# A two-layer relational graph network with residual LayerNorm: the first layer's bias moves from TensorE into ScalarE's relu, one VectorE operand form changes, and work is reordered

### Which function is being tuned?

```
out = x @ root + bias
for r in 16 types:
    s   = segment_sum(x[src] * (type == r), dst);  cnt = segment_sum(type == r, dst)
    out = out + blockdiag(s / max(cnt, 1), W[r])
h = relu(layer(x; W1, root1, bias1))
z = layer(h; W2, root2, bias2)
y = layernorm(x + z)          # over the 256 features, eps 1e-5
```

### What does the change do?

- Layer 1 of phase A loses the matmul that puts the bias into each bank. ScalarE adds the bias in the relu instead, and does the relu twice: once as plain fp32 into `h_full` (SBUF) and once as the high part. The low part is then a subtraction of two SBUF tiles, where it was a relu and a subtraction that read PSUM, and TensorE may write the bank again when ScalarE is done with it.
- ScalarE does the relu of half 0 ahead of `carry_rows`.
- VectorE does the four `moments` ahead of the summing matrix, with a 1x1 memset as a place for the wait.
- The summing matrix is a `scalar_tensor_tensor` with the inverse count as a second, broadcast tensor, where it was a `tensor_scalar` with two pointer scalars (both phases).
- In phase B ScalarE does the carry ahead of the copy of the transposed rows.

```diff
@@ set-up
-        b1_rows = sb("b1_rows", [P, D], F32R)
+        b1_col = sb("b1_col", [P, 2])
+        gate = sb("gate", [1, 1])
+        h_full = aa[:, 0:2, :, :].rearrange("p a b d -> p a (b d)")
@@ ScalarE, relu
-                nc.scalar.activation(ht_hi[:, j, 0:4 * m], psum[:, HT[j], 0:4 * m],
-                                     ACT.Relu).then_inc(h_copied, 1)
+                if g.at > 0:
+                    act.wait_ge(h_split, g.times(2, j - 1))
+                nc.scalar.activation(h_full[:, j, 0:4 * m], psum[:, HT[j], 0:4 * m], ACT.Relu,
+                                     bias=b1_col[:, j:j + 1])
+                nc.scalar.activation(ht_hi[:, j, 0:4 * m], psum[:, HT[j], 0:4 * m], ACT.Relu,
+                                     bias=b1_col[:, j:j + 1]).then_inc(h_copied, 1)
@@ ScalarE, step
+                if not past(g1):
+                    relu(g1, 0, size(g1))
                 carry_rows(n)
                 if not past(g1):
-                    relu(g1, 0, size(g1))
                     relu(g1, 1, size(g1))
@@ ScalarE, phase B
-            p_slots(act, ((6, p_normalise), (0, p_tx_copy), (2, p_carry), (4, p_deviation), (1, p_t2_copy)))
+            p_slots(act, ((6, p_normalise), (2, p_carry), (0, p_tx_copy), (4, p_deviation), (1, p_t2_copy)))
@@ VectorE, low_h
-                nc.vector.scalar_tensor_tensor(ht_lo[:, j, 0:4 * m], psum[:, HT[j], 0:4 * m], 0.0,
-                                               ht_hi[:, j, 0:4 * m].bitcast(F32), ALU.max,
-                                               ALU.subtract).then_inc(h_split, 1)
+                nc.vector.tensor_tensor(ht_lo[:, j, 0:4 * m], h_full[:, j, 0:4 * m],
+                                        ht_hi[:, j, 0:4 * m].bitcast(F32), ALU.subtract).then_inc(h_split, 1)
@@ VectorE, before_moments
+                nc.vector.memset(gate[:, :], 0.0)
@@ VectorE, suffix_matrix
-                nc.vector.tensor_scalar(smat[:, b, :], reach[:, :], col(start_sb, n.n), col(inv_sb, n.n),
-                                        ALU.is_ge, ALU.mult).then_inc(e.smat, 1)
+                nc.vector.scalar_tensor_tensor(smat[:, b, :], reach[:, :], col(start_sb, n.n),
+                                               col(inv_sb, n.n).broadcast_to([P, P]), ALU.is_ge,
+                                               ALU.mult).then_inc(e.smat, 1)
@@ VectorE, step
                     before_moments(n)
+                    moments(n, size(n))
                 if not past_chunks(n1):
                     suffix_matrix(ea, n1)
                 if live:
-                    moments(n, size(n))
                     scales(n, size(n))
@@ TensorE, layer1
-                    pe.wait_ge(h_split, g.times(2, -1 + j))
+                    pe.wait_ge(h_copied, g.times(2, -1 + j))
-                nc.tensor.matmul(psum[:, HT[j], 0:4 * m], b1_rows[:, cols], ones_r[:, 0:4 * m], start=True, stop=False)
...
-                                                start=False, stop=(k == 1 and part is xt_hi and root is root1_hi))
+                                                start=(k == 0 and root is root1_lo),
+                                                stop=(k == 1 and part is xt_hi and root is root1_hi))
```

More of the change, by code:

```diff
@@ L257, in program @@
                                     "y"))
-        LD_CONST = 12 * 16
+        LD_CONST = 14 * 16
         def col(tensor, n):
@@ L287, in _ @@
                 sp.dma_start(dst_ap, src_ap).then_inc(ld_const, 16)
+            for k in range(2):
+                sp.dma_start(b1_col[:, k:k + 1],
+                             b2[0, k * P:(k + 1) * P].rearrange("(p o) -> p o", o=1)).then_inc(ld_const, 16)
             for s in range(SEG):
@@ L376, in _ @@
             sp.wait_ge(ea.prod, NCH)
+            sp.wait_ge(h_split, 2 * (NG + 1))
             def p_loads(n):
@@ L522, in _ @@
             pool.wait_ge(xd_set, 1)
+            pool.wait_ge(h_split, 2 * (NG + 1))
             pool.wait_ge(a_out[0], 8 * NCH)
@@ L694, in _ @@
             nc.vector.memset(ones_r[:, :].bitcast(F32), 1.0)
-            nc.vector.memset(b1_rows[:, :].bitcast(F32), 0.0)
             nc.vector.memset(b2_rows[:, :, :].bitcast(F32), 0.0)
@@ L805, in _ @@
                                                 ALU.mult, ALU.add))
-            nc.vector.tensor_copy(b1_rows[0:2, :], bias_sel[:, 0:D])
             nc.vector.tensor_copy(b2_rows[0:2, 0, :], bias_sel[:, D:2 * D])
```

### What does the profiler show before the change?

The page is one execution under the profiler, slowest core; times in us unless marked ns, Lnnn a source line. Parts: engine busy times, 40 slices in busy tenths (PEclk is TensorE's granted clock), DMA queues, the critical chain, the costliest instruction groups (busy, mean ns, idle before and its releaser), DMA issues.

```text
span 3016.1 us, 54490 instructions
## 1 busy us (share of the span) xinstructions
PE 2611.0 (87%) x14642; PEld 2091.4 (69%) x14642; DVE 2562.6 (85%) x5226; ACT 1597.8 (53%) x3558; POOL 1817.4 (60%) x1630
## 2 busy tenths in 40 slices
PE   0279999999999999999999999978888888888887
PEld 0068777777777777777777777856666666666665
DVE  5858888888888888888888888878888888888887
ACT  0056666666666666666666666633333333333333
POOL 3766566566666665665566666656666666666664
PEclk9889999999999999999999999989999999999999
DMA  5435444444444444444444444444444444444331
GB/s 93 126 109 163 158 157 154 153 153 153 153 153 157 156 157 158 157 154 153 153 153 153 153 157 157 161 125 126 128 128 128 127 126 125 126 124 120 115 108 55
DMA packets 231130, 419.77 MB, mean 139 GB/s; under 512 B 48596, under 2 KB 153172, under 8 KB 230716
## 3 DMA queue, kind: packets, MB, share of 16 engines
q1 hardware_dynamic: 176300, 315.35, 32.3%
q0 software_dynamic: 51200, 94.10, 10.4%
q10 hardware_dynamic: 3584, 9.83, 1.2%
HBM read 248.41 MB, written 181.85 MB: 143 GB/s over the span
## 4 chain that ended last, share of the span: by engine, by line
PE 42%; DVE 26%; issue 18%; ACT 7%; POOL 3%; DMA 3%; DVEq 1%; SPq 0%; ACTq 0%; POOLq 0%
PE psum L1132 12%; PE psum L1165 7%; DVE st_d L850 6%; PE psum L1028 5%; PE psum L1013 5%; DVE ht_lo L829 4%; DVE work L894 4%; DVE work L888 4%; PE psum L1156 3%; DVE work L839 3%; ACT work L658 2%; DVE mv_d L860 2%; POOL onehot L453 2%; ACT sd_d L573 2%; ACT ht_hi L557 2%
## 5 line engine op out<-in xcount | busy, mean ns | idle before, releaser
L481 POOL TENSOR_TENSOR xt_lo<-work,xt_hi 128x512 fp32r<-128x512 f32 x392 | 507.6, 1295 | 562.7 <-ACT xt_hi L569 562.6
L888 DVE SCALAR_TENSOR_TENSOR work<-work,psum 128x1024 f32<-128x1024 f32 x400 | 486.3, 1216 | 11.2 <-issue 11.1
L894 DVE TENSOR_REDUCE work<-work 128x256 f32<-128x1024 f32 x400 | 486.4, 1216 | 7.0
L1028 PE MATMUL psum<-root_hi,ht_hi 128*128 128x256 f32 x1568 | 441.1, 281 | 0.0
L1028 PE MATMUL psum<-root_hi,ht_lo 128*128 128x256 f32 x1568 | 441.1, 281 | 0.0
L1028 PE MATMUL psum<-root_lo,ht_hi 128*128 128x256 f32 x1568 | 440.7, 281 | 0.0
L579 ACT ACTIVATE work<-work,nb_d,rs_d 128x256 f32<-128x256 f32 (+1 forms) x784 | 408.2, 598 | 1.4 <-DVE nb_d L868 1.3
L1132 PE MATMUL psum<-root_sb,work 128*128 128x256 f32 x1600 | 380.4, 381 | 0.8 <-ACT work L648 0.8
L829 DVE SCALAR_TENSOR_TENSOR ht_lo<-psum,ht_hi 128x512 fp32r<-128x512 f32 x392 | 267.1, 681 | 103.1 <-ACT ht_hi L557 102.9
L876 DVE TENSOR_SCALAR work<-iota_sb,start_sb,inv_sb 128x128 f32<-128x128 f32 x400 | 321.1, 803 | 35.3 <-DVE st_d L850 26.3
L473 POOL DMA_INDIRECT out_y<-work,first_dst x200 | 204.2, 1021 | 213.1 <-ACT work L677 212.5
(11 more groups left out here) (122 smaller groups left out, 5538.4 us busy)
## 6 DMA issues: line engine op xcount, KB each, us to landing
work<-in_x SPq DMA_DIRECT2D x195, 512.0 KB, 3.8
out_y<-work SPq DMA_DIRECT2D x195, 512.0 KB, 3.3
src_rows<-work SPq DMA_DIRECT2D x200, 128.0 KB, 2.9
agg<-work SPq DMA_DIRECT2D x200, 128.0 KB, 3.2
work<-src_rows SPq DMA_DIRECT2D x200, 128.0 KB, 2.1
work<-agg SPq DMA_DIRECT2D x200, 128.0 KB, 2.1
trow<-typ_slots ACTq DMA_DIRECT2D x31, 240.0 KB, 2.9
work<-in_x,src_sb POOLq DMA_INDIRECT x200, 4.2
```

What stands on the lines that cost most here:

```text
L481: nc.gpsimd.tensor_tensor(xt_lo[:, b, k, 0:4 * m], xt[:, k, 0:4 * m], xt_hi[:, b, k, 0:4 * m].bitcast(F32), ALU.subtract).then_inc(xt_spli ...
L888: nc.vector.scalar_tensor_tensor(out_ap, four, scalar, w_ap, op, ALU.mult).then_inc(e.prod, 1)
L894: nc.vector.tensor_reduce(msg[:, b, :].rearrange("p (b o) -> p o b", o=4), prod[:, b, :].rearrange("p (o b i) -> p o b i", o=4, i=4), AX.X ...
L1028: last = nc.tensor.matmul(psum[0:m, ZB, a * D:(a + 1) * D], part[:, j, t * m:(t + 1) * m], root[:, j, :], start=False, stop=(a == 1 and j ...
```

### How fast was the old version?

| what | value |
|---|---|
| time, median of 3 (lowest to highest) | 3017.42 us (3016.82 to 3024.27) |
| profiled execution: its own time, its span | 3018.01 us, 3016.1 us |
| busy share PE / DVE / ACT / POOL | 87% / 85% / 53% / 60% |
| phase A, 1000 to 1500 us: busy PE / DVE / ACT / POOL | 469.4 / 440.2 / 331.0 / 300.7 us |
| phase B, 2500 to 2950 us: busy PE / DVE / ACT / POOL | 395.8 / 387.9 / 174.8 / 276.8 us |
| phase A, 1000 to 2000 us: PE psum L1022 waits for DVE work L839 | 57.6 us, 101 times |
| phase A, 1000 to 2000 us: DVE ht_lo L829 waits for ACT ht_hi L557 | 39.8 us, 105 times |
| phase B, 2100 to 2900 us: PE psum L1165 waits for ACT work L658 | 95.9 us, 161 times |

### What did the forecast say?

Two loops were taken to set the time: phase A's through VectorE's residual sum and TensorE's layers, phase B's through layer 2's wait for the carry. 3017 - 45 - 80 gave about 2892 us; forecast 2888 us, range 2790 to 2940 us.

### Did it help?

The edit saved 6.1% of the run time.

The changed kernel takes 2834.71 us (2831.03 to 2838.22, 4 runs), the kernel before 3019.49 us in the same comparison. The ratio is 0.9386, 95% interval [0.9367, 0.9405]: 185 us or 6.1% faster. The profiled execution has a span of 2831.1 us.

A forecast was written before the change was run, and what follows sets the result against it.

The forecast's parts named there:

- Phase A's: Phase A, half 1's path to the residual sum and layer 2: net -0.23 us per group, -45 us for 196 groups.
- term for the moments: Phase A, VectorE: the moments (0.36 us) lie inside the matrix's hold, off the path: -0.36 us per group.
- term for the relu order: Phase A, ScalarE: the carry now stands before half 1's doubled relu, costing about 0.03 us more per group.
- term for the bias: Phase A, half 1: bias matmul leaves the path, -0.23 us; doubled relu adds 0.60 us, of which 0.27 us costs nothing.
- The cover: Phase A, half 1: 0.27 us of the second relu is free; high part ready at 1009.10, taken by VectorE at 1009.37.
- The matrix is still held: Phase A, VectorE: the summing matrix's new form, with two SBUF tensors, is held by GpSimd's subtraction as long as before.
- the rival on the fast side: Phase A: new matrix not held by GpSimd, so 1.19 us of hold leaves the path; about 2780 us, chance 0.3.
- Phase B: Layer 2's 0.59 us wait for the carry ends, jitter keeps a third: -0.4 us per chunk, -80 us for 200.

### Why was the prediction right, and where its terms were off?

The prediction gave 2888 us with a range of 2790 to 2940 us; 2834.71 us was measured. The direction and the range held. The sum was -45 us for phase A and -80 us for phase B, which makes 2892 us; the traces show -120.1 and -70.9 us. Phase B's term was right. Phase A's was not: it came to under two fifths of what was gained. Its term for the moments was too small, its term for the relu order had the wrong sign, and its term for the bias put the cost too low. That the total still fell inside the range is in part luck, since the range reached down to 2790 us, next to a rival (a matrix that is not held, 2780 us) that did not come about in the changed kernel.

**The main cause of the gain is the order of work, not the bias.** Putting the four moments ahead of the summing matrix is the largest part: with them behind it again and all else as changed, the kernel took 2971.53 us and its phase A 135.8 us longer. The carry ahead of ScalarE's copy in phase B is the second: done alone in the kernel before, it took that from 3023.63 to 2953.39 us, all of it in phase B. The relu of half 0 ahead of the carry in phase A is the third: with that order undone phase A took 52.8 us longer (2886.63 us in all). The new form of the matrix did nothing measurable in the changed kernel (2827.40 us with the old form). The bias part cost time: with the bias matmuls and the single relu put back, the kernel took 2786.35 us, 42.3 us less in phase A.

**Moments, predicted at -0.36 us per group: the mechanism was right, the term too small.** The step said that the moments go into the stretch in which GpSimd's subtraction holds the matrix. Done alone, the move came to 71.6 us over 196 groups, 0.37 us each. But the prediction left out what follows the moments: ScalarE's square root, with its two hand-overs some 0.37 us (the moments end at 1012.58 in the kernel before, the reciprocal starts at 1012.95), went into the hold as well. That the move alone came out at the predicted size is therefore no proof of the term: there, VectorE and the carry took over as the limit. In the changed kernel the stretch from the low part's start to the sum's end fell from 4.58 to 3.66 us, and TensorE's wait for the sum from 91.8 to 11.7 us in 1500 us. With all other parts in place the move is worth 135.8 / 196 = 0.69 us per group.

**Relu order, predicted at +0.03 us: the sign was wrong.** The prediction counted only that the carry now stands in front of half 1's relu. It left out that the carry waits for VectorE's reduction, and that half 0's relu waited behind it. The low part of half 0 and two statistics then stood in front of the low part of half 1, which restarts TensorE. With the old order put back into the changed kernel this cost 52.8 us of phase A, so the new order is worth -0.27 us per group there. The timeline of the kernel before shows the same queue (L597 carry, L557 relu of half 0, L850 statistics of half 0, L829 low part of half 1):

```profile
1007.17 0.40 ACT L597 COPY work<-work 2x256 f32<-2x256 f32 x1 [0.50 <-DVE work L894]
...
1007.48 0.58 ACT L557 ACTIVATE ht_hi<-psum 128x512 fp32r<-128x512 f32 x1
...
1008.71 0.74 DVE L850 BATCH_NORM_STATS2 st_d<-work 128x6 f32<-128x256 f32 x2
...
1009.37 0.67 DVE L829 SCALAR_TENSOR_TENSOR ht_lo<-psum,ht_hi 128x512 fp32r<-128x512 f32 x1
```

**Bias, predicted at -0.23 us for the matmul and +0.33 us for the second relu after what it could hide: the sign was right, the size half.** The net was +0.10 us; the run with the bias part undone gives +42.3 / 196 = +0.22 us. The cover was the weak term: the prediction let 0.27 us of the second relu cost nothing, because VectorE took half 1's high part that much after it was ready (1009.10 against 1009.37). The rows above show what VectorE was doing then: half 0's low part and statistics, late behind the carry. The new order takes that lateness away, and with it the cover: in the changed kernel VectorE took the high part 0.02 us after it was ready (1109.75 against 1109.77). Its work on half 0 had ended at 1109.68, behind half 0's relu, which is doubled too and has no term in the prediction. Without the cover the prediction's own terms give +0.37 us, more than was measured; no run shows where the difference went. The trace with the bias part undone shows TensorE busy for 500.00 of 500 us in steps of 8.36 us. With the two matmuls gone TensorE would have 0.46 us less to do, but it waits 52.0 us in 1500 us for the low parts. That the second relu is what makes them late is read from the traces; it was not measured apart from the matmuls. Nor was another difference: in the kernel with the bias part undone the matrix was not held. TensorE's wait for the sum in the changed kernel (11.7 us in 1500 us) puts that at no more than some 13 of the 42.3 us.

**The matrix is still held, as predicted.** In the step shown of the changed kernel it took 1.06 us and ended 0.15 us after GpSimd's subtraction; in phase B, where GpSimd only issues transfers, it took 0.32 us (the prediction put its own work at some 0.25 us). So the rival on the fast side, a matrix that is not held (2780 us), did not come about. The Trainium skill, "SBUF — State Buffer", section "Who interferes with whom", names two SBUF inputs as enough for contention with GpSimd's reads; this trace agrees.

**Phase B, predicted at -0.4 us per chunk: right in size, and in its first half in mechanism.** The step said that TensorE's 0.59 us wait for the carry ends, and that jitter between two nearly full engines keeps a third of it. It measured -70.9 / 200 = -0.35 us. TensorE's wait for the carry fell from 0.59 to 0.21 us. What kept the rest is VectorE's own loop, and no jitter shows: the chain of waits there lies on VectorE alone, in steps that repeat, and VectorE no longer waits for TensorE but for its own statistics.

The parts do not add up: alone, the moments gave 71.6 us, and undone last, 135.8 us. Moved alone, they left VectorE's own loop, with the carry in front of half 0's relu in it, as the next limit.

### What carries over to other kernels?

When an instruction is held by something that will not go away, put in front of it, in its engine's queue, whatever another engine waits for: here one swapped pair hid both the moments and the square root that depends on them, and was worth 136 us with the other parts in place, 72 us alone. In a fixed queue order, an operation that waits for a late partner (here the carry) belongs behind those whose inputs are ready. Before slack is booked as cover for added work, ask what makes it: here it came from a wait that another part of the same change removed. Taking work off the busiest engine pays only if what replaces it does not lengthen the way by which that engine is restarted; test each part of such a change by undoing it alone, since here one part of a clear win was a loss of about 50 us.

### What did the runs show of the hardware?

In the kernel with the bias part undone the matrix started 0.05 us ahead of GpSimd's subtraction and was not held (0.32 us). The next VectorE operation that reads two SBUF tensors, the tiny `nb_d` of 128x4, was held in its place:

```profile
1104.70 0.32 DVE L881 SCALAR_TENSOR_TENSOR work<-iota_sb,start_sb,inv_sb 128x128 f32<-128x128 f32 x1
1105.15 0.18 DVE L871 RECIPROCAL rs_d<-sd_d 128x4 f32<-128x4 f32 x1
1105.36 0.84 DVE L873 SCALAR_TENSOR_TENSOR nb_d<-mv_d,rs_d 128x4 f32<-128x4 f32 x1
```

GpSimd's subtraction, from the same stretch:

```profile
1104.75 1.43 POOL L483 TENSOR_TENSOR xt_lo<-work,xt_hi 128x512 fp32r<-128x512 f32 x1 [1.94 <-ACT xt_hi L572]
```

`nb_d` ended at 1106.20 and the subtraction at 1106.18. The median of `nb_d` over 196 groups was 841 ns, against 163 ns in the changed kernel; the reciprocal between them, with one input, took 0.18 us (0.17 us in the changed kernel). So here a VectorE operation with two SBUF inputs was held beside a GpSimd operation that reads two SBUF tiles, even one as small as this, and an operation with one input was not. The old form of the matrix in the kernel before also shows a start before GpSimd's (1010.86 against 1010.92) and was held all the same; what decides such a near tie was not tried. Nor was whether the old form would have been held in the kernel with the bias part undone.
